# A post-norm decoder layer on one core: q and k as two float32r parts instead of three bfloat16 parts, heads on two row groups of TensorE

## The chip, the cores and the metric

One NeuronCore of a Trainium2 chip runs the whole layer in one launch. The metric is the device time of that launch in microseconds (us); smaller is better. The core's engines are named as the profile names them: PE is TensorE's matmul side, PEld its weight loads, DVE VectorE, ACT ScalarE, POOL GpSimd, SP the engine that issues most DMAs.

## The reference

16 sequences of 256 tokens with 256 channels pass through three sublayers, each followed by a residual sum and a LayerNorm without weights.

```
x = layernorm(x + attn(x))       # 16 heads of 16, token i sees i-8 .. i+8
x = layernorm(x + xattn(x, ctx)) # 16 heads of 16, keys = 77 of the context, then 256 own
x = layernorm(x + ffn(x))        # router, top 2 of 8 experts, silu(x Wg) * (x Wu) @ Wd, F = 1024
```

Both attentions are an exact softmax in float32: `softmax(q k^T / 4) v`, with the row maximum subtracted. The experts' sums are over float32 products too.

## The kernel before

The program is a row of five blocks, each with its own engine programs and a barrier behind it. Buffers carry the block's letter.

**a** (`project_first`): for each of 16 steps (one sequence a step, two sets of buffers in turn) PE computes q, k and v of the first attention in float32. ACT and DVE split q and k, and the context's keys, into three bfloat16 parts: ACT copies the high part (L247, L250), DVE subtracts it (`a_res`, L269, L273), ACT copies the middle part (L252, L255), DVE subtracts again (L276, L280). SP stores the parts and the values to HBM scratch. The values are stored with 16 ones behind the 16 values of each head.

**b** (`attention`, cross False): the banded attention, 16 steps. A head's score needs six of the nine products of parts. So `load_qk` puts 96 rows into `qs` and `ks` (q parts 1 2 3, 1 2, 1 against k parts 3, 2 3, 1 2 3 in matching order), one DMA per run of parts, three for q and three for k, for each half of the heads. A matmul over the 96 rows gives a head's score. Every head is scored twice. `maximum` (L548, L551) makes the scores of the next step's heads with queries on the partitions, into bank `sm`, and DVE takes the row maxima (`nm`, L899). POOL splits these into three bfloat16 parts (L1123 to L1126), PE turns them round, ACT drains them (`nmT`) and SP writes them as rows 96 to 98 of `qs`; `ks` has ones there. `scores` (L570, L573) makes the scores with keys on the partitions, over all 99 rows, so that the maximum is subtracted by the matmul, and ACT takes the exponential out of bank `st` (L792). In both, one matmul over 128 rows first writes the band's mask (identity times mask, 272 columns), and two matmuls of 136 columns each add the scores. `weigh` (L609) multiplies probabilities and values, four heads beside each other on 32 columns of the array each; the ones behind the values give the softmax's denominator. Then come the output projection with the residual (L638, L641), LayerNorm, a turn of x (L653), and q, k, v of the second attention (L661, L676), which ACT, DVE and POOL split into three parts again (POOL L1135, L1136).

**c** (`attention`, cross True): the same for the second attention without a mask. A maximum is one matmul of 333 columns (L545, 32 a step, in three banks), a score two of 256 (L567), and the context's 77 keys make a third bank `tl` (L584) with an exponential of its own (L796). PE runs its pieces in an order written out by hand in `step`; `more_maxima` puts the next step's maxima between them. Projection, logits (L684) and ranks of the router lie in that order too.

**e** (`experts`): 39 tiles of 256 rows, float32 as two float32r parts and three products, 256 columns each (L1319 to L1321, L1334 to L1336). At its start DVE plans the tiles, SP clears the rows behind each expert's tokens with zeros, and then loads the first tile.

**o** (`finish`): the last LayerNorm in eight rounds of 512 KB.

Engines wait for one another by semaphores; each engine runs its own program in order.

Of the kernel before, what the change touches and what calls it, by code (L numbers as in the profile page):

```python
# [10 lines left out]
P = 128  # L11
# [27 lines left out]
PLANES = {"q": [(0, 3), (0, 2), (0, 1)], "k": [(0, 3), (1, 3), (2, 3)]}  # L39
ROWS = 6 * D  # L40
# [79 lines left out]
def kept_at(b, plane):  # L120

    return 2 - plane if b else plane


def project_first(nc, hbm, kept):


    fp32, bf16 = mybir.dt.float32, mybir.dt.bfloat16
    ALU = mybir.AluOpType
    ctx = ExitStack()  # L130
    with ctx:
# [9 lines left out]
        res = sb("a_res", [P, 2, 2, KT * N])  # L141
        planes = sb("a_planes", [P, 2, 2, 3, KT * N], bf16)
        cres = sb("a_cres", [P, 2, KT * NCTX])
        cplanes = sb("a_cplanes", [P, 2, 3, KT * NCTX], bf16)
        vo = sb("a_vo", [P, 2, TT, H, 2 * D])
# [4 lines left out]
        ones_set = sem("a_ones_set")  # L150
        q_filled, k_filled, v_filled = sem("a_q_filled"), sem("a_k_filled"), sem("a_v_filled")
        high_ready, res_ready, mid_ready = sem("a_high_ready"), sem("a_res_ready"), sem("a_mid_ready")
# [6 lines left out]
        def _(sp):  # L159
            sp.dma_start(w[:], hbm["wqkv"].rearrange("(k p) n -> p k n", p=P)).then_inc(weights_loaded, 16)  # L160

            def load(st):
# [12 lines left out]
                if st.low == st.high == 3:  # L175
                    sp.wait_ge(stored[0], 64)
                    load_qk(sp, hbm, kept, False, 0, 0, 0)
# [3 lines left out]
            def store(st):  # L181
                for b, name in ((0, "q1"), (1, "k1")):
# [3 lines left out]
                                 planes[:, st.par, b].rearrange("p l (m t) -> p l m t", m=KT)  # L186
                                 ).then_inc(stored[st.par], 16)
                sp.dma_start(hbm["k2"][bass.ds(st.s, 1), :, :, N:].rearrange("a l (m p) t -> p (a l) m t", p=P),
                             cplanes[:, st.par].rearrange("p l (m t) -> p l m t", m=KT)
# [4 lines left out]
                             vo[:, st.par].rearrange("p t h d -> p t (h d)")).then_inc(stored[st.par], 16)  # L194
# [9 lines left out]
        def _(pe):  # L204
            pe.wait_ge(weights_loaded, 16)

            def project(st):
                pe.wait_ge(x_loaded[st.par], st.half * 32 + 32)
                if st.since(2):
                    pe.wait_ge(res_ready, st.s * 3 - 3)  # L210
                    pe.wait_ge(v_ready, st.s - 1)
# [17 lines left out]
        def _(act):  # L229
# [10 lines left out]
            act.wait_ge(ones_set, 1)  # L240

            def split(st):
# [4 lines left out]
                nc.scalar.copy(cplanes[:, st.par, kept_at(1, 0)], cT[:, st.par]).then_inc(high_ready, 1)  # L247
                for b, filled in ((0, q_filled), (1, k_filled)):
                    act.wait_ge(filled, st.s + 1)
                    nc.scalar.copy(planes[:, st.par, b, kept_at(b, 0)], ps[st.par][b][:]).then_inc(high_ready, 1)  # L250
# [6 lines left out]
                nc.scalar.copy(vo[:, st.par, :, :, 0:D],  # L257
                               ps[st.par][2][:].rearrange("p (t h d) -> p t h d", t=TT, h=H)).then_inc(v_ready, 1)
# [4 lines left out]
        def _(dve):  # L263
            nc.vector.memset(vo[:, :, :, :, D:], 1.0).then_inc(ones_set, 1)

            def split(st):

                dve.wait_ge(high_ready, st.s * 3 + 1)
                nc.vector.tensor_tensor(cres[:, st.par], cT[:, st.par], cplanes[:, st.par, kept_at(1, 0)],  # L269
                                        ALU.subtract).then_inc(res_ready, 1)  # L270
                for b in range(2):
                    dve.wait_ge(high_ready, st.s * 3 + (b + 2))
                    nc.vector.tensor_tensor(res[:, st.par, b], ps[st.par][b][:],  # L273
                                            planes[:, st.par, b, kept_at(b, 0)], ALU.subtract).then_inc(res_ready, 1)
                dve.wait_ge(mid_ready, st.s * 3 + 1)
                nc.vector.tensor_tensor(cplanes[:, st.par, kept_at(1, 2)], cres[:, st.par],  # L276
# [1472 lines left out]
```

## Time and profile before

| | us |
|---|---|
| three runs | 1707.85, 1719.63, 1707.9; median 1707.9 |
| the profiled execution | 1711.17, of which the span of instructions is 1709.4 |
| block a, first matmul to last | 9.6 to 124.4 |
| block b, first maximum to last score | 132.8 to 470.5 |
| block c, first maximum to last score | 498.2 to 937.8 |
| block e, from its first matmul of experts | 981.6 |

The profiled execution is 3.3 us above the median. Busy shares in the page are means over five blocks with different limits, so they are read block by block. A matmul's duration in the trace runs from its start to its end through the array and overlaps with the next; what a matmul costs in a dense stream is the distance between two starts.

### The profile page before, as it was taken

Reading aid. Unit: us, or ns where it says so; the run is one execution under the profiler, and the core shown is the slowest. Engines: PE = TensorE matmul, PEld = TensorE weight load, DVE = VectorE, ACT = ScalarE, POOL = GpSimd, SP = SyncE. Lnnn points to the kernel's source line nnn. Section 1 sums busy time; section 2 is a strip of 40 time slices with the busy share of each in tenths; the row PEclk is TensorE's granted clock in tenths of the full one; section 3 lists DMA queues with packets and bytes.
Section 4 is the critical chain, followed back from the end, with each engine's and each line's share of the span. In section 5 each row is a group of like instructions: output and inputs, shape, how many; then the busy total and the mean of one; then the engine's idle time right before and its main releaser. Section 6 shows DMA issues by size and latency. Waiting matters only on the chain. (4 is left out here: it accounts for less than half of the span.)

```text
span 1709.4 us, 39541 instructions
## 1 busy us (share of the span) xinstructions
PE 1527.6 (89%) x12700; PEld 1220.1 (71%) x12700; DVE 1099.8 (64%) x2639; ACT 836.9 (49%) x1646; POOL 817.3 (48%) x898
## 2 busy tenths in 40 slices
PE   6866999999969899999998299999999999999990
PEld 5754777777734444444444199999999999999990
DVE  3444666666546777887876377676676767676654
ACT  3442444444414545545456155555555555555544
POOL 2000222222310121222212288989898998989870
PEclk9996999999967989999999699999999999999995
DMA  9996788889842645645552267666675756566636
GB/s 225 263 269 130 173 195 189 206 191 191 194 126 65 184 117 132 150 121 139 136 121 70 89 235 238 191 222 208 202 228 192 234 178 239 188 223 207 212 83 203
DMA packets 224240, 305.93 MB, mean 179 GB/s; under 512 B 53680, under 2 KB 180656, under 8 KB 209200
## 3 DMA queue, kind: packets, MB, share of 16 engines
q1 hardware_dynamic: 208032, 283.97, 59.5%
q0 software_dynamic: 14304, 18.75, 5.3%
q10 hardware_dynamic: 1840, 2.41, 0.5%
q8 instruction: 34, 0.56, 0.1%
q14 instruction: 30, 0.25, 0.0%
HBM read 226.45 MB, written 77.82 MB: 178 GB/s over the span
## 5 line engine op out<-in xcount | busy, mean ns | idle before, releaser
L896 DVE TENSOR_REDUCE c_nm<-c_sm 128x1 f32<-128x333 f32 x512 | 241.7, 489 | 90.1 <-PE c_sm L545 87.4
L1507 POOL TENSOR_TENSOR e_wd<-wd_raw,e_wd 128x512 fp32r<-128x512 f32 x156 | 236.8, 1518 | 12.7
L792 ACT ACTIVATE c_pm<-c_st 128x512 f32<-128x512 f32 x256 | 139.5, 597 | 196.1 <-PE c_st L567 195.7
L1429 DVE TENSOR_TENSOR e_gu_lo<-gu_raw,e_gu_hi 128x1024 fp32r<-128x1024 f32 x156 | 205.7, 1319 | 46.1 <-ACT e_gu_hi L1349 46.1
L1349 ACT CAST e_gu_hi<-gu_raw 128x1024 fp32r<-128x1024 f32 x156 | 163.6, 1050 | 126.8 <-PE e_u L1321 110.5
L1449 DVE TENSOR_TENSOR e_h<-e_u,e_silu 128x512 f32<-128x512 f32 x156 | 107.3, 688 | 165.9 <-PE e_u L1321 163.5
L1493 POOL DMA_INDIRECT scratch_sum<-e_y,e_home x78 | 173.2, 2221 | 46.3 <-issue 25.1
L1334 PE MATMUL e_y<-e_wd,e_h_hi 128*128 128x256 f32 x624 | 179.6, 288 | 0.0
L1319 PE MATMUL e_g<-e_x_hi,e_gu_hi 128*128 128x256 f32 x624 | 175.4, 281 | 1.4 <-DVE e_x_lo L1434 1.4
L1336 PE MATMUL e_y<-e_wd,e_h_lo 128*128 128x256 f32 x624 | 176.3, 283 | 0.0
L545 PE MATMUL c_sm<-ks,qs 96*128 96x333 bf16 x512 | 162.2, 330 | 14.8 <-PEq L347 8.1
L1321 PE MATMUL e_g<-e_x_hi,e_gu_lo 128*128 128x256 f32 x624 | 175.2, 281 | 0.0
L1320 PE MATMUL e_g<-e_x_lo,e_gu_hi 128*128 128x256 f32 x624 | 175.1, 281 | 0.0
L1335 PE MATMUL e_y<-e_wd,e_h_hi 128*128 128x256 f32 x624 | 175.0, 281 | 0.0
L1319 PE MATMUL e_u<-e_x_hi,e_gu_hi 128*128 128x256 f32 x624 | 174.8, 280 | 0.0
L1320 PE MATMUL e_u<-e_x_lo,e_gu_hi 128*128 128x256 f32 x624 | 174.8, 280 | 0.0
L1321 PE MATMUL e_u<-e_x_hi,e_gu_lo 128*128 128x256 f32 x624 | 174.7, 280 | 0.0
L1123 POOL CAST b_nmp<-b_nm 128x32 bf16<-128x32 f32 x16 | 3.4, 210 | 345.9 <-DVE b_nm L899 345.9
L1454 DVE TENSOR_TENSOR e_h_lo<-e_h,e_h_hi 128x512 fp32r<-128x512 f32 x156 | 149.3, 957 | 2.7 <-ACT e_h_hi L1372 2.7
L899 DVE TENSOR_REDUCE b_nm<-b_sm 128x2 f32<-128x272 f32 x256 | 107.7, 430 | 52.6 <-PE b_sm L551 49.2
L1506 POOL CAST e_wd<-wd_raw 128x512 fp32r<-128x512 f32 x156 | 136.6, 876 | 5.0 <-DMA wd_raw<-in_wd 5.0
L792 ACT ACTIVATE b_pm<-b_st 128x272 f32<-128x272 f32 x256 | 92.5, 396 | 87.3 <-PE b_st L573 83.8
(201 smaller groups left out, 3879.5 us busy)
## 6 DMA issues: line engine op xcount, KB each, us to landing
gu_raw<-in_wg SPq DMA_DIRECT2D x39, 1024.0 KB, 6.8
gu_raw<-in_wu SPq DMA_DIRECT2D x39, 1024.0 KB, 9.7
wd_raw<-in_wd SPq DMA_DIRECT2D x39, 1024.0 KB, 4.8
va<-scratch_v SPq DMA_DIRECT2D x32, 512.0 KB, 6.8
qs<-scratch_q SPq DMA_DIRECT2D x64, 192.0 KB, 3.1
e_xs<-scratch_xs SPq DMA_DIRECT2D x39, 260.0 KB, 9.4
scratch_v<-a_vo SPq DMA_DIRECT2D x16, 512.0 KB, 5.9
qs<-scratch_q SPq DMA_DIRECT2D x64, 128.0 KB, 3.1
```

The lines of the kernel that those rows point to most:

```text
L792: nc.scalar.activation(pm[:, g % 2, h % HU], st_bank[e][:, 0:wide], ACT.Exp, scale=SCALE).then_inc(st_drained, 1)
L896: nc.vector.reduce_max(nm[:, st.par, n // TT, n % TT:n % TT + 1], sm_bank[n % sms][:, 0:NK], AX.X, negate=True).then_inc(sm_drained, 1)
L1319: nc.tensor.matmul(out, hi, x_hi[:, k], start=(k == 0), stop=False)
L1320: nc.tensor.matmul(out, hi, x_lo[:, k], start=False, stop=False)
L1321: last = nc.tensor.matmul(out, lo, x_hi[:, k], start=False, stop=(k == KT - 1))
L1334: nc.tensor.matmul(out, hi, wd[:, st.par, m, 0], start=(m == 0), stop=False)
L1335: nc.tensor.matmul(out, hi, wd[:, st.par, m, 1], start=False, stop=False)
L1336: last = nc.tensor.matmul(out, lo, wd[:, st.par, m, 0], start=False, stop=(m == FM - 1))
L1349: nc.scalar.copy(gu_hi[:, :, :, cut], gu_raw[:, st.par, :, :, cut]).then_inc(gu_high, 1)
L1429: nc.vector.tensor_tensor(gu_lo[:, :, :, cut], gu_raw[:, st.par, :, :, cut], gu_hi[:, :, :, cut], ALU.subtract).then_inc(gu_split, 1)
L1493: pool.indirect_dma_start(out=hbm["sum"], out_offset=bass.IndirectOffsetOnAxis(ap=home[:, st.par, t:t + 1], axis=0), in_=y[:, st.par, t], ...
L1507: nc.gpsimd.tensor_tensor(wd[:, st.par, cut, 1], wd_raw[:, cut], wd[:, st.par, cut, 0], ALU.subtract).then_inc(wd_split, 1)
```

## The change

q and k, and the context's keys, are kept as two float32r parts of 4 bytes (high, and the rest). Three of the four products are summed, so a head takes 48 rows (q parts 1 2, 1 against k parts 1, 1 2; `PLANES`, `ROWS`). Even heads lie on partitions 0 to 47, odd heads on 64 to 111 (`row_group`); the maxima, now two parts, are the two rows behind them, with ones in `ks`. HBM rows of q and k become 1 KB instead of 512 B; a half of the heads takes eight DMAs instead of six. In a and b the middle parts and their subtractions are gone (the `mid` copies of ACT, `a_res`, POOL's `low`). DVE writes the second part itself. Values are stored and loaded without ones, head fastest; the ones stand once in `va[..., C:]`, and a head's stationary operand is a strided view. The heads' matmuls go through `heads`. In c the maxima run even, odd, even, odd, and `scores_pair` replaces two calls of `scores`. Planning and clearing move from e's start to c's end (`plan`, `pad_regions`), and o reads and writes four rows of a token group as one run.

```diff
-PLANES = {"q": [(0, 3), (0, 2), (0, 1)], "k": [(0, 3), (1, 3), (2, 3)]}
-ROWS = 6 * D
+PLANES = {"q": [(0, 2), (0, 1)], "k": [(0, 1), (0, 2)]}
+ROWS = 3 * D
+LOADS = 8
+NKP = N + P
...
+def row_group(h):
+
+    return 64 * (h % 2), h // 2
...
-                act.wait_ge(res_ready, st.s * 3 + 1)
-                nc.scalar.copy(cplanes[:, st.par, kept_at(1, 1)], cres[:, st.par]).then_inc(mid_ready, 1)
-                for b in range(2):
-                    act.wait_ge(res_ready, st.s * 3 + (b + 2))
-                    nc.scalar.copy(planes[:, st.par, b, kept_at(b, 1)], res[:, st.par, b]).then_inc(mid_ready, 1)
...
+                    nc.vector.tensor_tensor(planes[:, st.par, b, 1], ps[st.par][b][:], planes[:, st.par, b, 0],
+                                            ALU.subtract).then_inc(low_ready, 1)
...
+        view = hbm[name + which].rearrange("s l (d g e) t -> s e (l d) g t", g=H // 2, e=2)
+        for e in range(2):
+            row = 64 * e
+            for lo, hi in PLANES[name]:
+                sp.dma_start(dst[row:row + (hi - lo) * D, par, gs, 0:n],
...
+            def heads(a, st, h, rows, lo, n):
+
+                at, g = row_group(h)
+                return a[at:at + rows, st.par, g, lo:lo + n].bitcast(fp32r)
...
-                h, t = (n // TT, n % TT) if cross else (n, 0)
+                h, t = (n // 4 * 2 + n % 2, n % 4 // 2) if cross else (n, 0)
...
+                    last = nc.tensor.matmul(out[:, 0:NK + 1], heads(qs, st, h, ROWS, t * P, P),
+                                            heads(ks, st, h, ROWS, 0, NK + 1), start=True, stop=True)
...
+                nc.tensor.matmul(out[:, 0:TT * WIN], identb[:], maskb[:], start=True, stop=False,
+                                 skip_group_check=True)
+                for c in range(TT):
+                    last = nc.tensor.matmul(
+                        out[:, c * WIN:(c + 1) * WIN], heads(ks, st, h, ROWS + 2, c * P, P),
+                        heads(qs, st, h, ROWS + 2, W0[c], WIN), start=False, stop=(c == TT - 1),
+                        skip_group_check=True)
...
+            def scores_pair(st, pair, c):
+
+                if pair == 0 and c == 0:
+                    pe.wait_ge(nm_loaded[st.par], st.half * 64 + 64)
+                for e in range(2):
+                    h = 2 * pair + e
+                    if c == 0 and (st.since(1) or pair >= 1):
+                        pe.wait_ge(st_drained, st.s * H + (h - 1))
+                    last = nc.tensor.matmul(st_bank[e][:, c * N:(c + 1) * N], heads(ks, st, h, ROWS + 2, c * P, P),
+                                            heads(qs, st, h, ROWS + 2, 0, N), start=True, stop=True)
+                    if c == TT - 1:
+                        last.then_inc(st_filled, 1)
...
-                    lhsT = va[0:kc, st.par, c, g * HU + j]
+                    lhsT = va[0:kc, st.par, c].rearrange("p (d h) -> p d h", h=H)[:, :, g * HU + j]
...
+            def pad_regions():
+
+                sp.wait_ge(zeros_set, 1)
+                zeros = kept["zeros"]
+                sp.dma_start(hbm["sum"][B * N:].rearrange("(t p) n -> p t n", p=P), zeros[:, :, 0:C]).then_inc(padded, 16)
+                sp.dma_start(hbm["xs"][SPARE:].rearrange("(t p) n -> p t n", p=P), zeros[:]).then_inc(padded, 16)
+                sp.wait_ge(tail_ready, 1)
+                for e in range(NE):
+                    row = sp.value_load(kept["tail_of"][0:1, e:e + 1], min_val=0, max_val=SPARE - TM)
+                    sp.dma_start(hbm["xs"][bass.ds(row, TM)].rearrange("(t p) n -> p t n", p=P), zeros[:]
+                                 ).then_inc(padded, 16)
+                sp.wait_ge(padded, (NE + 2) * 16)
...
-            def low(st):
-                for b in range(2):
-                    pool.wait_ge(res_ready, st.s * 2 + (b + 1))
...
-            return hbm[name].rearrange("b (t p) n -> p (b t) n", p=P)[:, part(i)]
+            return hbm[name].rearrange("b t n -> (b t) n").rearrange("(p i) n -> p i n", p=P)[:, part(i)]
```

In b the heads' matmuls keep their places in PE's order: one of 272 columns and two of 136 for each head. In c the order changes. PE of the kernel before, the projection of the last step between two score pairs and the pair behind it (`c_m` is the output projection, `c_sm` maxima, `c_st` scores, `c_tl` the context's scores):

```order
L638 MATMUL c_m<-resid,consts 128x256
L641 MATMUL c_m<-wp,c_on 128x256
L545 MATMUL c_sm<-ks,qs 128x333 x2
L641 MATMUL c_m<-wp,c_on 128x256
L545 MATMUL c_sm<-ks,qs 128x333
L567 MATMUL c_st<-qs,ks 128x256 x2
L545 MATMUL c_sm<-ks,qs 128x333
L567 MATMUL c_st<-qs,ks 128x256 x2
L545 MATMUL c_sm<-ks,qs 128x333
L584 MATMUL c_tl<-qs,ks 77x256 x2
```

The same place on PE after the change:

```order
L667 MATMUL c_m<-resid,consts 128x256
L670 MATMUL c_m<-wp,c_on 128x256
L567 MATMUL c_sm<-ks,qs 128x334 x2
L670 MATMUL c_m<-wp,c_on 128x256
L567 MATMUL c_sm<-ks,qs 128x334
L604 MATMUL c_st<-qs,ks 128x256 x2
L567 MATMUL c_sm<-ks,qs 128x334 x2
L604 MATMUL c_st<-qs,ks 128x256 x2
L615 MATMUL c_tl<-qs,ks 128x256 x2
```

Each `c_st` pair was one head's two halves and is now an even and an odd head's same half; the two maxima stand between the halves.

SP's queue from c's end into e before, with e's barrier at the branches:

```order
L473 DMA scratch_sum<-c_xn 128x2x256 x2
L347 UNCONDITIONAL_BRANCH
L1251 UNCONDITIONAL_BRANCH
L1263 DMA scratch_sum<-e_zeros 128x2x256
L1259 TENSOR_LOAD e_tail_of
L1259 ISA x2
L1260 ISA
L1260 DMA scratch_xs<-e_zeros 128x2x260
```

And after, where the rest of the clearing (seven more times the four rows that end in a DMA) stands before the branches:

```order
L475 DMA scratch_sum<-c_xn 128x2x256 x2
L493 DMA scratch_sum<-zeros 128x2x256
L494 DMA scratch_xs<-zeros 128x2x260
L497 TENSOR_LOAD tail_of
L497 ISA x2
L498 ISA
L498 DMA scratch_xs<-zeros 128x2x260
...
L340 UNCONDITIONAL_BRANCH
L1290 UNCONDITIONAL_BRANCH
L1292 DMA e_xs<-scratch_xs 128x2x260
```

The clearing moved ahead of the barrier, and the first tile's load is the first thing behind it.

## Rows read from the trace of the kernel before

**Rows 1.** Windows of a, b, c, e: us; busy PE, PEld, DVE, ACT, POOL; clock, DMA share.
```profile
20.00:120.00 100.00, 78.82 (x334) 65.27 (x334) 42.28 (x83) 44.62 (x97) 0.00 (x0) 0.94 1.08 262
160.00:460.00 300.00, 291.75 (x2919) 221.76 (x2918) 188.45 (x590) 135.20 (x361) 81.87 (x131) 1.00 0.86 186
520.00:930.00 410.00, 377.38 (x3120) 190.92 (x3119) 315.62 (x1139) 217.08 (x469) 90.44 (x145) 0.97 0.51 128
985.00:1650.00 665.00, 663.49 (x5621) 663.29 (x5621) 457.27 (x496) 368.12 (x570) 598.47 (x566) 1.00 0.64 210
```

**Rows 2.** Timeline of PE in b: start us, us, then the matmuls; weighing, dense heads.
```profile
310.63 0.67 PE L609 MATMUL b_pv<-b_pm,va 128*32 128x136 f32 x16
...
311.55 0.28 PE L548 MATMUL b_sm<-maskb,identb 128*128 128x272 bf16 x1
311.66 0.28 PE L551 MATMUL b_sm<-ks,qs 96*128 96x136 bf16 x2
311.78 0.28 PE L570 MATMUL b_st<-maskb,identb 128*128 128x272 bf16 x1
```

**Rows 3.** Timeline of PE in b: weighing on 32 columns between heads.
```profile
316.94 0.28 PE L551 MATMUL b_sm<-ks,qs 96*128 96x136 bf16 x2
317.15 0.44 PE L609 MATMUL b_pv<-b_pm,va 128*32 128x136 f32 x8
317.52 0.29 PE L548 MATMUL b_sm<-maskb,identb 128*128 128x272 bf16 x1
```

**Rows 4.** Timeline of PE's weight loads in c: those of the logits.
```profile
933.67 0.97 PEld L684 LDWEIGHTS c_m<-rw,c_xnT 128*128 128x128 f32 x8 [0.41 <-ACT c_xnT L810]
```

**Rows 5.** Timeline of PE in c: maxima between weighing, and weighing alone.
```profile
707.08 0.32 PE L545 MATMUL c_sm<-ks,qs 96*128 96x333 bf16 x1
707.32 0.64 PE L609 MATMUL c_pv<-c_pm,va 128*32 128x256 f32 x8
707.90 0.32 PE L545 MATMUL c_sm<-ks,qs 96*128 96x333 bf16 x1
...
941.83 1.07 PE L609 MATMUL c_pv<-c_pm,va 128*32 128x256 f32 x16 [0.46 <-DVE c_turned L907]
```

**Rows 6.** Timeline of PE in c: a maximum, one head's scores, a maximum.
```profile
702.32 0.30 PE L545 MATMUL c_sm<-ks,qs 96*128 96x333 bf16 x1
702.46 0.38 PE L567 MATMUL c_st<-qs,ks 99*128 99x256 bf16 x2
702.68 0.31 PE L545 MATMUL c_sm<-ks,qs 96*128 96x333 bf16 x1
```

**Rows 7.** Timeline of ACT in c: two pairs' first exponentials, with nothing waited for between.
```profile
702.88 1.09 ACT L792 ACTIVATE c_pm<-c_st 128x512 f32<-128x512 f32 x2 [2.54 <-PE c_st L567]
...
704.33 0.60 ACT L792 ACTIVATE c_pm<-c_st 128x512 f32<-128x512 f32 x1
```

**Rows 8.** Timeline of a: DVE's two subtractions of q and k in one step.
```profile
66.22 1.29 DVE L273 TENSOR_TENSOR a_res<-a_ps,a_planes 128x512 f32<-128x512 f32 x2 [0.17 <-ACT a_planes L250]
...
67.65 1.29 DVE L280 TENSOR_TENSOR a_planes<-a_res,a_planes 128x512 bf16<-128x512 f32 x2
```

**Rows 9.** Timelines of b's last split and of e's start.
```profile
488.96 0.69 DVE L967 TENSOR_TENSOR b_res<-b_m,b_planes 128x512 f32<-128x512 f32 x1 [1.29 <-ACT b_planes L820]
...
490.47 1.15 POOL L1136 TENSOR_TENSOR b_planes<-b_res,b_planes 128x512 bf16<-128x512 f32 x1
...
971.28 1.04 ACT L1349 CAST e_gu_hi<-gu_raw 128x1024 fp32r<-128x1024 f32 x1 [14.91 <-PEq L347]
...
976.14 0.39 SPq L1267 DMA_DIRECT2D e_xs<-scratch_xs  x1
```

**Rows 10.** Timeline of PE in c: one float32 matmul of 256 columns, which counts as two.
```profile
716.55 0.59 PE L641 MATMUL c_m<-wp,c_on 128*128 128x256 f32 x2
716.99 0.31 PE L545 MATMUL c_sm<-ks,qs 96*128 96x333 bf16 x1
```

More of the change, by code:

```diff
@@ L117, in link @@
         self.wait(apart)
-def kept_at(b, plane):
-    return 2 - plane if b else plane
+def row_group(h):
+    return 64 * (h % 2), h // 2
 def project_first(nc, hbm, kept):
-    fp32, bf16 = mybir.dt.float32, mybir.dt.bfloat16
+    fp32, fp32r = mybir.dt.float32, mybir.dt.float32r
     ALU = mybir.AluOpType
@@ L397, in attention @@
             base = kept["count"]
+            over = sb("over", [P, NE, LEVELS])
+            filled = sb("filled", [P, NE])
+            below = sb("below", [P, NE, NE])
+            ends = sb("ends", [P, NE])
+            skip = sb("skip", [P, NE])
+            past = sb("past", [P, NTILE, NE])
+            past2 = sb("past2", [1, NTILE, NE])
+            rowf = sb("rowf", [1, NTILE])
+            tailf = sb("tailf", [1, NE])
         else:
             w = kept["wx"]
[L400 to L402 removed]
+            planes = sb("planes", [P, 2, 2, KT * N], fp32r)
+            vo = sb("vo", [P, TT, C])
         st_bank = [bank(f"st{i}") for i in range(2)]
@@ L526, in _ @@
             store_x(last)
-            if not cross:
+            if cross:
+                pad_regions()
+            else:
                 store_projected(last)
@@ L544, in maximum @@
                 if cross:
-                    last = nc.tensor.matmul(out[:, 0:NK], qs[0:ROWS, st.par, h, t * P:(t + 1) * P],
-                                            ks[0:ROWS, st.par, h, 0:NK], start=True, stop=True)
+                    last = nc.tensor.matmul(out[:, 0:NK + 1], heads(qs, st, h, ROWS, t * P, P),
+                                            heads(ks, st, h, ROWS, 0, NK + 1), start=True, stop=True)
                 else:
@@ L582, in scores_context @@
                     pe.wait_ge(tl_drained, st.s * (H // 2) + pair)
-                for e in range(2):
-                    last = nc.tensor.matmul(tl_bank[0:NCTX, e * N:(e + 1) * N],
-                                            ks[:, st.par, pair * 2 + e, N:], qs[:, st.par, pair * 2 + e],
-                                            start=True, stop=True)
+                for i in range(2):
+                    h = pair // 2 * HU + pair % 2 + 2 * i
+                    last = nc.tensor.matmul(tl_bank[:, i * N:(i + 1) * N], heads(ks, st, h, ROWS + 2, N, P),
+                                            heads(qs, st, h, ROWS + 2, 0, N), start=True, stop=True)
                 last.then_inc(tl_filled, 1)
@@ L731, in step @@
                         turn_maxima(nxt)
-                    then(scores, st, 2 * pair)
-                    then(scores, st, 2 * pair + 1)
                     if cross:
+                        scores_pair(st, pair, 0)
+                        more_maxima()
+                        more_maxima()
+                        scores_pair(st, pair, 1)
                         scores_context(st, pair)
+                    else:
+                        then(scores, st, 2 * pair)
+                        then(scores, st, 2 * pair + 1)
                     if pair == 0:
```

306 lines of the change are left out of this document (119 added, 187 removed).

## The prediction

> **What bounds the kernel now.** I read the page's shares first and then windows of the blocks, because the shares are means. In b PE is busy 291.75 of 300 us at full clock, the 2.4 GHz level, with DVE at 188 and POOL at 82 [rows 1]: PE is the bound, with 2.75% of slack. In c it is busy 377 of 410, DVE 316: PE first, DVE not far behind, and some waits. In a the DMA share is 1.08 with PE at 79%: transfers and the loop through the two buffers set the pace. In e PE is full, and e's matmuls are untouched. So the question is what the change does to PE in b and c; what it takes from ACT, DVE and POOL there was beside PE's work.
>
> Then the timelines of PE, for the distance between starts. In b a head costs 0.23 us: 0.11 for the mask's 272 columns, 0.12 for the two matmuls of 136, so 0.06 each [rows 2]. That is dense: bfloat16's weight loads are wholly hidden. Wherever PE goes to weighing and back (32 columns of the array instead of all), more passes than columns explain. The two matmuls ahead of it take 0.21 instead of 0.12, so 0.09 on the way in. The eight weighing records take 0.37 to the next start [rows 3]; eight more of them lengthen the group from 0.44 to 0.67, which is 0.23 for eight [rows 2, 3], so 0.14 on the way out. A round trip costs 0.23 in b. In c it is the same: 0.24 after a maximum instead of its own 0.14 [rows 5, 6], and 0.58 to the next start against 0.43 for eight (1.07 less 0.64) [rows 5], so 0.10 and 0.15, together 0.25.
>
> **The change part by part, b.** Before, everything but the weighing and the turned maxima ran over all 128 rows of the array (96 and 99 rows count as such). After, the heads' matmuls stand on 48 or 50 rows of one half, and the mask's matmul stays on 128. In PE's order each head is mask, two, mask, two: one round trip between row arrangements for each head, 512 of them (256 maxima, 256 scores). No row shows what a change of rows costs; the nearest are those of columns. Bounds: nothing, and 0.25. I take the 0.23 of b's own rows, as both are the array's arrangement changing under a full stream: 512 x 0.23 = 118 us. It cannot be below nothing, since the columns streamed stay the same.
>
> The Trainium skill speaks against the change here: "TensorEngine Tiling (Array Packing)", Key Properties, says that going to another tiling mode, not only another tile, drains TensorE, and its list counts 64 rows as such a mode. No run here shows it for rows; the rows on columns agree that a drain has a price. By that sentence the 118 us are due, without it they are nothing.
>
> Weight loads in 4 bytes are the second term. Eight of the logits, 128 columns of float32 each and next to nothing to stream (8 columns), take 0.97 us, so 0.12 each [rows 4]. The first load of a head hides behind the mask (0.11), the second can only hide behind 0.06 of streaming: +0.055 a head, 28 us. Bounds: 0, if the load is hidden deeper, and 0.12 twice less 0.12, 61 us; I take 28, since e streams at 0.118 a matmul with a load for each (663.49 by 5621) [rows 1] and so hides one load behind one matmul of 256 columns. The strided weights of the weighing have no row at all: a load of 32 columns is short beside its matmul, I take nothing; if it doubled, a quarter of the logits' 0.12, 0.03, would go on top, at 2560 records and half of it exposed 38 us.
>
> PE's own idle time takes some of this up: 8.25 of 300 us, 9 over b. b: 118 + 28 - 9 = +137 us.
>
> POOL's two splits per step, ACT's and DVE's part of it and the halved pieces of the DMAs lie beside PE's work in b: nothing, as long as PE is the bound; it becomes more so. At b's end they show once: POOL's last operation ended at 491.6, DVE's subtraction at 489.65 [rows 9], of which the values' store, now last, gives back some: -1.5. The maxima's rows go by four DMAs instead of three, which only SP's queue sees: nothing.
>
> **c.** New are eleven changes of arrangement a step, where before all was on 128 rows: eight around the projection's four pieces, two around the turn of x, one behind the logits. Those around the weighing were there. 5.5 round trips x 0.25 x 16 = +22 us, bounds 0 and 22.
>
> Even beside odd may overlap. A pair's maxima cost 0.14 each and a head's two scores 0.22 [rows 6]. If weight loads follow one another at 0.12, a pair of maxima takes 0.24 instead of 0.28 or a bit more, and scores gain nothing: about 0.06 x 8 pairs x 16 steps = -8 us. If both matmuls and both loads run side by side, two maxima give back 0.14 and the four scores 0.22: 0.37 x 8 x 16 = -47. I take -8: e's pace shows loads that fill PEld as fully as PE (663.29 of 665) [rows 1], and ACT cannot follow in any case: three exponentials of a pair take 1.45 us (702.88 to 704.33) [rows 7], more than PE's 0.96 (two maxima, four scores and two of the context). The order has a price too: ACT's first exponential now waits for a pair's six matmuls instead of two, and behind the second exponential five matmuls of 0.12 stand against the context's exponential of 0.48, up to 0.1 x 8 x 16 = 13 us; ACT has half its time free [rows 1], so nothing, with 13 as the bound. c: +14.
>
> **a, e and the end.** In a the second subtraction and ACT's middle copies leave the loop: DVE's first pair ends at 67.51, its second at 68.94 [rows 8], 1.43 us, once in a loop of two steps, eight times: -11 at most. The bytes grow a little (four-byte parts, against values without ones), and the DMA engines are full [rows 1], so half: -6. At e's start the first tile's load came 4.9 us after ACT's first piece [rows 9] and needs no longer wait; but the clearing now holds up c's barrier, eight loads of a row number with a DMA. I take -1, bounds -5 and +4. The last block's pieces of 4 KB: -1.
>
> **Sum.** 137 + 14 - 1.5 - 6 - 1 - 1 = +141 on the execution's 1711.2, so 1852; the median lies 3.3 lower and rests on undisturbed runs, 1849. The switch is the one price that no row shows for rows rather than columns and is likelier to be a little under than over it, as half of the array stays as it was: with 0.21 it is 118 - 10, and I say **1840**. This case has its own range from 1780 (0.12 a round trip in b) to 1875.
>
> **Rivals.** *Changing rows is free.* A row group is then no more than a choice of partitions, and PE streams on. For it: the columns streamed and PE's order in b stay as they are. Against it: each round trip of columns costs 0.23. Then b pays loads alone, 28 - 9 = +19, c gains 8, the rest 9.5: 1711.2 + 1.5, from the median 1709; 1685 to 1725. It decides below 0.03 us a round trip.
>
> *Side by side.* Faster than before: changing rows is free and the two halves of the array work at once, loads too. Place: c's pairs, -47, of which ACT's 1.45 a pair leaves perhaps 35; b's second load is then hidden too. 1707.9 - 35 - 9.5 = 1663, to 1690. For it: PE leads in c; against it: ACT and DVE's 316 of 410 [rows 1] stand right behind. It decides when a pair of scores takes under 0.2 us instead of 0.22 twice. The Trainium skill's "TensorE: Matmul & The Clock Gate", Part 3, says that matmuls on different row groups run concurrently; no row here has two such matmuls.
>
> *Short float32r is slow.* e's float32r has 256 columns; b's would have 136. If they ran as float32 does, 0.44 for 256 columns [rows 10], a matmul of 136 takes 0.23 instead of 0.06: 0.17 x 1024 = +174 in b. Without the price of changing rows, 1707.9 + 174 - 9 - 8 - 9.5 = 1855; with it 1990. For it: nothing but that no row shows a short one; against: e's 0.118 is the price of its columns and no more.
>
> **How the numbers follow.** Forecast 0.50, free rows 0.25, side by side 0.13, slow float32r 0.12. About 1% (17 us) is what a measurement of this kernel tells from no change. Of the free-rows case 0.07 lies below 1691, 0.13 within 1%, 0.05 above. Faster 0.13 + 0.07 = 0.20, same 0.13, slower 0.50 + 0.05 + 0.12 = 0.67. The range from 1680 to 1880 leaves out most of side by side (0.10) and the upper half of slow float32r (0.06).
>
> **What would show it.** In b after: PE's starts from mask to the first of two, the second of two, the next mask; I expect 0.2, 0.12 and 0.15 to 0.2, a head at 0.5 and a step at 28 us instead of 20. In c: whether an even and an odd matmul start closer than 0.1, and 0.1 to 0.15 lost around each piece of the projection. In a: steps shorter by under half a microsecond. If mask and heads follow one another as before, the forecast is wrong in its largest term; if the three distances are right but b's step is not longer, PE was not b's bound.

## The result, and the profile after

The changed kernel takes 2215.74 us (median of four runs, 2214.06 to 2217.76) against 1709.81 for the kernel before (four runs, 1707.85 to 1719.63): the ratio is 1.294, with a 95% interval from 1.291 to 1.297. The forecast was 1840, from 1680 to 1880; the sign is right and the size is not.

First the same stretches as [rows 1], in the same columns:

```profile
20.00:110.00 90.00, 78.40 (x341) 65.23 (x340) 22.62 (x42) 25.62 (x57) 0.00 (x0) 0.97 1.01 295
160.00:740.00 580.00, 579.51 (x3027) 387.14 (x3028) 215.82 (x613) 151.54 (x379) 26.37 (x45) 0.74 0.35 96
800.00:1440.00 640.00, 618.85 (x3086) 334.63 (x3078) 322.09 (x1129) 217.16 (x466) 83.07 (x115) 0.53 0.29 76
1495.00:2155.00 660.00, 660.00 (x5593) 659.82 (x5592) 429.46 (x493) 370.98 (x568) 593.56 (x563) 1.00 0.64 208
```

PE is busy in all of b and 97% of c. DVE's 322 us in c are what they were (316), spread over more time. What is new stands behind the busy times: the granted clock is 0.74 in b and 0.53 in c, where it was 1.00 and 0.97. The page's slices say the same, busy PE above, clock below:

```profile
PE   6879999999999799999999999959999999999992
...
PEclk9955877686777855555555555669999999999996
```

Split by starts of rows in PE's timeline, where equal matmuls in turn make one row, in us of the two profiled executions:

| stretch | before | after | difference |
|---|---|---|---|
| start to b's first maximum | 132.6 | 121.8 | -10.8 |
| b, first maximum to last score | 337.9 | 621.1 | +283.2 |
| from there to c's first maximum | 27.7 | 26.2 | -1.5 |
| c, first maximum to last score | 438.9 | 677.3 | +238.4 |
| from there to e's first matmul of experts | 44.5 | 41.3 | -3.2 |
| e, first to last | 684.2 | 682.3 | -1.9 |
| from there to the end | 43.6 | 42.5 | -1.1 |

A step (start of the last row of scores less that of the first, masks included, by 16) went from 20.06 to 37.44 us in b and from 26.24 to 41.08 in c.

PE's timeline in b, answering to [rows 2], once at full clock and once at half:

```profile
327.81 0.29 PE L587 MATMUL b_st<-maskb,identb 128*128 128x272 bf16 x1
328.03 0.44 PE L590 MATMUL b_st<-qs,ks 50*128 50x136 f32 x2
328.41 0.29 PE L587 MATMUL b_st<-maskb,identb 128*128 128x272 bf16 x1
...
313.34 0.41 PE L587 MATMUL b_st<-maskb,identb 128*128 128x272 bf16 x1
313.68 0.69 PE L590 MATMUL b_st<-qs,ks 50*128 50x136 f32 x2
314.31 0.41 PE L570 MATMUL b_sm<-maskb,identb 128*128 128x272 bf16 x1
```

At full clock a head costs 0.22 from the mask to its two matmuls and 0.38 from there to the next mask, 0.60 together (0.59 in most) where it was 0.23. At half clock it costs 0.97. Windows of 4 us (PE alone, then clock and DMA) show what lies between:

```profile
304.00:308.00 4.00, 4.00 (x23) 1.00 0.96 286
308.00:312.00 4.00, 4.00 (x29) 0.70 0.02 6
312.00:316.00 4.00, 4.00 (x14) 0.50 0.09 22
...
324.00:328.00 4.00, 4.00 (x14) 0.66 0.00 0
328.00:332.00 4.00, 4.00 (x21) 1.00 0.00 0
```

PE is busy throughout. From 304 to 309 us it ran heads, mask and two matmuls in turn, and a first group of weighing; then the clock fell from 1.00, the level of 2.4 GHz, to 0.50, that of 1.2 GHz. From 324 to 327 it ran the 128-row matmuls of q's projection; then the clock was back:

```profile
324.18 3.22 PE L690 MATMUL b_m<-b_xnT,wx 128*128 128x256 f32 x8
```

In c, answering to [rows 6], one of the few places at full clock shows even and odd heads:

```profile
1050.47 0.42 PE L567 MATMUL c_sm<-ks,qs 48*128 48x334 f32 x1
1050.47 0.39 PE L604 MATMUL c_st<-qs,ks 50*128 50x256 f32 x1
1050.70 0.32 PE L567 MATMUL c_sm<-ks,qs 48*128 48x334 f32 x1
1050.73 0.28 PE L604 MATMUL c_st<-qs,ks 50*128 50x256 f32 x1
1050.85 0.32 PE L567 MATMUL c_sm<-ks,qs 48*128 48x334 f32 x1
1050.86 0.43 PE L604 MATMUL c_st<-qs,ks 50*128 50x256 f32 x2
```

A maximum on one row group and a score on the other start together, within 0.03 us. So row groups do work side by side. The Trainium skill's "TensorE: Matmul & The Clock Gate", Part 3, says that they do, and this trace agrees. Most of c looks like this instead, at half clock, answering to [rows 5]:

```profile
1010.12 1.09 PE L639 MATMUL c_pv<-c_pm,va 128*32 128x256 f32 x8
1011.13 0.65 PE L567 MATMUL c_sm<-ks,qs 48*128 48x334 f32 x1
1011.71 1.09 PE L639 MATMUL c_pv<-c_pm,va 128*32 128x256 f32 x8
```

The weighing, untouched but for its strided weights, takes 1.01 us to the next start instead of the 0.58 of [rows 5], and the logits' eight loads 1.78 instead of the 0.97 of [rows 4]. The lower clock is paid by every matmul in the stretch, also by those that the change leaves alone.

### The profile page after: what moved, and what is told of

Same layout as the page of the kernel before. It is cut to its first block and busy times, and to the rows that moved or that the text cites. A ratio compares the mean times of both kernels' runs of the same rounds, so it can differ in the third digit from the quotient of the medians.

```text
span 2212.4 us, 39324 instructions
## 1 busy us (share of the span) xinstructions
PE 2070.2 (94%) x12700; PEld 1542.7 (70%) x12700; DVE 1085.2 (49%) x2589; ACT 831.6 (38%) x1598; POOL 748.7 (34%) x772
## 3 DMA queue, kind: packets, MB, share of 16 engines
q10 hardware_dynamic: 1840, 2.41, 0.4%
## 5 line engine op out<-in xcount | busy, mean ns | idle before, releaser
L926 DVE TENSOR_REDUCE c_nm<-c_sm 128x1 f32<-128x333 f32 x512 | 247.2, 496 | 296.6 <-PE c_sm L567 296.1
L929 DVE TENSOR_REDUCE b_nm<-b_sm 128x2 f32<-128x272 f32 x256 | 112.8, 440 | 272.6 <-PE b_sm L573 271.2
L1486 POOL TENSOR_TENSOR e_wd<-wd_raw,e_wd 128x512 fp32r<-128x512 f32 x156 | 241.3, 1547 | 12.7
L567 PE MATMUL c_sm<-ks,qs 48*128 48x334 f32 x512 | 220.2, 574 | 6.7 <-PEq L340 6.0
L567 PEld LDWEIGHTS c_sm<-ks,qs 48*128 48x128 f32 x512 | 117.2, 291 | 145.8 <-DVE c_nm L926 88.5
L1411 DVE TENSOR_TENSOR e_gu_lo<-gu_raw,e_gu_hi 128x1024 fp32r<-128x1024 f32 x156 | 193.0, 1238 | 29.1 <-ACT e_gu_hi L1369 24.6
L826 ACT ACTIVATE b_pm<-b_st 128x272 f32<-128x272 f32 x256 | 100.1, 396 | 271.3 <-PE b_st L590 270.9
L604 PE MATMUL c_st<-qs,ks 50*128 50x256 f32 x512 | 165.5, 469 | 16.5 <-ACT c_pm L826 11.1
L1472 POOL DMA_INDIRECT scratch_sum<-e_y,e_home x78 | 162.8, 2087 | 44.5 <-issue 25.9
```

What stands on the lines that cost most here:

```text
L567: last = nc.tensor.matmul(out[:, 0:NK + 1], heads(qs, st, h, ROWS, t * P, P), heads(ks, st, h, ROWS, 0, NK + 1), start=True, stop=True)
L604: last = nc.tensor.matmul(st_bank[e][:, c * N:(c + 1) * N], heads(ks, st, h, ROWS + 2, c * P, P), heads(qs, st, h, ROWS + 2, 0, N), start= ...
L826: nc.scalar.activation(pm[:, g % 2, h % HU], st_bank[e][:, 0:wide], ACT.Exp, scale=SCALE).then_inc(st_drained, 1)
L926: nc.vector.reduce_max(nm[:, st.par, h, t:t + 1], sm_bank[n % sms][:, 0:NK], AX.X, negate=True).then_inc(sm_drained, 1)
L1411: nc.vector.tensor_tensor(gu_lo[:, :, :, cut], gu_raw[:, st.par, :, :, cut], gu_hi[:, :, :, cut], ALU.subtract).then_inc(gu_split, 1)
L1486: nc.gpsimd.tensor_tensor(wd[:, st.par, cut, 1], wd_raw[:, cut], wd[:, st.par, cut, 0], ALU.subtract).then_inc(wd_split, 1)
```

## The experiments

My theory after the first look, called "rows": matmuls over less than all rows lower the granted clock, and each change between 64 and 128 rows costs a drain. The rivals: short float32r matmuls or their loads are slow ("float32r"); the clock falls because of 4-byte data ("data"); the price is the changes alone, as the forecast had it. Each kernel but side ran once; the kernel before beside them took 1711.88 to 1737.65 us, so I compare by blocks of the trace. Blocks that are the same in several kernels show how far that carries: b's step is 37.44, 37.45 and 38.43 in after, one_group and order_before, c's 41.08, 41.46 and 40.88 in after, mask_half and mask_pairs. Each expectation says what its kernel leaves out. The table has the step of b and c as above, and the granted clock of a window inside each; before and after are the profiled executions, side's time is a median.

| kernel | us | b step | b clock | c step | c clock |
|---|---|---|---|---|---|
| before | 1711.17 | 20.06 | 1.00 | 26.24 | 0.97 |
| after | 2214.27 | 37.44 | 0.74 | 41.08 | 0.53 |
| all_rows | 1793.52 | 22.09 | 0.97 | 30.44 | 0.95 |
| mask_half | 1964.65 | 21.73 | 0.96 | 41.46 | 0.51 |
| one_group | 2297.64 | 37.45 | 0.74 | 46.24 | 0.51 |
| bf16_48 | 2043.48 | 29.52 | 0.80 | 37.08 | 0.59 |
| bf16_66 | 1772.19 | 20.49 | 0.97 | 29.46 | 0.79 |
| mask_half_one | 2098.30 | 25.37 | 0.86 | 46.24 | 0.51 |
| mask_pairs | 2148.92 | 33.50 | 0.78 | 40.88 | 0.53 |
| zero_pad | 1770.88 | 21.81 | 0.98 | 29.66 | 0.98 |
| order_before | 2225.99 | 38.43 | 0.72 | 40.66 | 0.51 |
| all_rows_order | 1736.03 | 21.58 | 1.00 | 27.41 | 0.99 |
| switch_only | 1846.14 | 26.34 | 0.97 | 26.51 | 0.96 |
| no_switch | 1745.96 | 20.51 | 1.00 | 26.23 | 0.97 |
| side | 1704.24 | 20.16 | 1.00 | 26.52 | 0.97 |

**all_rows.**

```diff
-                return a[at:at + rows, st.par, g, lo:lo + n].bitcast(fp32r)
+                return a[0:64 + rows, st.par, g, lo:lo + n].bitcast(fp32r)
```

> The changed kernel, but each head's matmul runs over all rows of the two groups (112 for a maximum, 114 for a score), so an even and an odd head give the sum of their two scores; the maximum is subtracted once. Everything else, loads and bytes too, stays. Theory 'rows' (half of the array's rows in use lowers TensorE's granted clock, and going between 64 and 128 rows costs a drain): both causes are gone, the granted clock is back over 0.95 in b and c, a head of b takes 0.23 to 0.30 us instead of 0.59 at full clock, a step of c 26 to 28 us instead of 41; in all 1690 to 1760 us. Rival 'float32r' (short float32r matmuls, or their loads of 4-byte weights, are slow, whatever the rows): a head of b stays at 0.5 to 0.6 us; 1900 us or more. Rival 'data' (the clock falls because of 4-byte data, not of rows): the clock stays at 0.5 to 0.75.

Windows of b and c, and a head of b in PE's timeline:

```profile
148.00:482.00 334.00, 330.70 (x2978) 283.36 (x2976) 206.76 (x602) 140.41 (x369) 26.10 (x45) 0.97 0.58 159
547.00:1014.00 467.00, 421.10 (x3072) 278.89 (x3072) 317.38 (x1124) 214.68 (x461) 83.21 (x115) 0.95 0.41 105
```

```profile
329.86 0.29 PE L571 MATMUL b_sm<-maskb,identb 128*128 128x272 bf16 x1
329.90 0.43 PE L574 MATMUL b_sm<-ks,qs 112*128 112x136 f32 x2
330.17 0.29 PE L588 MATMUL b_st<-maskb,identb 128*128 128x272 bf16 x1
```

The clock is back with the same 4-byte data, which refutes "data"; a head takes 0.31 us, which refutes "float32r" as the main cause and leaves it 0.08 a head (0.31 less 0.23). The total was outside what I expected, by c: 30.4 a step, not 26 to 28. That is taken up by the last pair of runs on c's order.

**mask_half.**

```diff
-                nc.tensor.matmul(out[:, 0:TT * WIN], identb[:], maskb[:], start=True, stop=False,
+                at = row_group(h)[0]
+                nc.tensor.matmul(out[:, 0:TT * WIN], identb[at:at + 64], maskb[at:at + 64], start=True, stop=False,
```

> The changed kernel, but in b the mask's matmul runs over the 64 rows of the head's own group instead of 128; the mask of the other 64 positions is left out. So mask and scores of a head have the same 64 rows, and nothing of their columns changes. Theory 'changing rows' as in the forecast: the price lies between mask and scores, so a head of b falls from 0.59 us at full clock to 0.25 to 0.30, some 150 us in all: 2050 to 2080 us, if the clock stays as it is. Theory 'clock': the clock of b stays at 0.74 or falls lower, towards the 0.53 of c, as the 128-row matmuls in it are fewer; with both, 2080 to 2200 us. Rival 'float32r': a head stays at 0.55 to 0.59 us at full clock; 2200 us or more. c stays at 41 us a step by all.

b's step fell to 21.73, more than I expected (the total is below every range), and its clock rose to 0.96 with fewer rows in use than before, against my theory's "stays or falls". PE's timeline shows what may be one cause, and mask_half_one tests it: a maximum and a score of two heads now run side by side:

```profile
331.82 0.29 PE L571 MATMUL b_sm<-maskb,identb 64*128 64x272 bf16 x1
331.83 0.29 PE L589 MATMUL b_st<-maskb,identb 64*128 64x272 bf16 x1
331.86 0.31 PE L574 MATMUL b_sm<-ks,qs 48*128 48x136 f32 x1
331.87 0.31 PE L592 MATMUL b_st<-qs,ks 50*128 50x136 f32 x1
```

**one_group.**

```diff
-    return 64 * (h % 2), h // 2
+    return 0, h // 2
```

> The changed kernel, but the odd heads' matmuls read the even heads' rows 0 to 49, so that all of a step's heads lie on one row group; loads and bytes stay (odd heads' scores are those of the even ones). If matmuls of two row groups run side by side, c loses that: at its half clock a step goes from 41 us to 44 to 48, 2260 to 2330 us in all. If they only follow one another, nothing changes: 2216 us within 10. In b mask, score, mask, score alternate in any case, so its head stays at 0.59 us at full clock by both.

c's window:

```profile
800.00:1520.00 720.00, 709.38 (x3081) 420.05 (x3080) 324.38 (x1129) 219.36 (x463) 83.14 (x115) 0.51 0.25 68
```

A step of c takes 46.24: side by side is worth 5.2 us a step, 83 us over c at its half clock (0.51 here against 0.53 is in that). b's step is the same to 0.01 us.

**bf16_48** (the same cut in all the heads' matmuls).

```diff
-                    last = nc.tensor.matmul(out[:, 0:NK], qs[0:ROWS, st.par, h, t * P:(t + 1) * P],
-                                            ks[0:ROWS, st.par, h, 0:NK], start=True, stop=True)
+                    last = nc.tensor.matmul(out[:, 0:NK], qs[0:48, st.par, h, t * P:(t + 1) * P],
+                                            ks[0:48, st.par, h, 0:NK], start=True, stop=True)
```

> The kernel before, with three bfloat16 parts and no row groups, but its heads' matmuls run over the first 48 of their 96 and 99 rows; half of the products and the subtracted maximum are left out. Loads, bytes, order and columns stay. Theory 'rows': the clock of b and c falls to 0.5 to 0.75 and a head of b takes 0.45 to 0.6 us at full clock instead of 0.23; 2050 to 2200 us. If rows set only the clock and not the price of a change: a head stays at 0.23 at full clock, 0.46 at half; 1900 to 2100 us. Rivals 'float32r' and 'data': nothing changes, 1700 to 1715 us.

Both parts of the theory hold in bfloat16, with none of the change's other edits, though b's clock of 0.80 fell less than I expected and the total lies 7 us under its range. c's window, and b at full clock:

```profile
690.00:1255.00 565.00, 555.57 (x3014) 248.65 (x3007) 320.32 (x1109) 218.20 (x448) 89.21 (x145) 0.59 0.36 92
```

```profile
330.85 0.29 PE L570 MATMUL b_st<-maskb,identb 128*128 128x272 bf16 x1
331.07 0.29 PE L573 MATMUL b_st<-qs,ks 48*128 48x136 bf16 x2
331.30 0.29 PE L570 MATMUL b_st<-maskb,identb 128*128 128x272 bf16 x1
```

A head takes 0.45 us against 0.23, so 0.22 for a round trip.

**bf16_66** (48 becomes 66 in the same places).

> The kernel before, its heads' matmuls over the first 66 of their 96 and 99 rows: few rows, but more than 64, so that nothing lies on one row group and no arrangement changes (a part of the products and the subtracted maximum are left out). Theory 'rows in use': the clock falls with the rows, to 0.6 to 0.85 in b and c, 1850 us or more, while a head of b stays at 0.23 us at full clock. Theory 'arrangement' (only the 64-row arrangement and its drains lower the clock): nothing changes, clock 0.97 to 1.00, 1700 to 1720 us.

Windows of b and c:

```profile
162.00:469.00 307.00, 299.95 (x2942) 226.56 (x2941) 190.64 (x596) 136.59 (x363) 81.88 (x131) 0.97 0.85 183
536.00:987.00 451.00, 433.42 (x3053) 210.23 (x3049) 314.17 (x1121) 214.29 (x457) 90.41 (x145) 0.79 0.46 116
```

Few rows alone lower the clock of c, with no row group and no new change of arrangement: 0.79 with 66 rows, against 0.97 with 96 and 99. With 48 rows it is 0.59, but those bring c's new changes of arrangement too. In b, where masks and projections over 128 rows lie between, 66 rows take only 0.03, far less than I expected, and the total lies between the two theories.

**mask_half_one** (mask_half and one_group together).

> The kernel mask_half with all heads on the rows of the even ones: in b neither a change between 64 and 128 rows within the heads nor two row groups at a time. mask_half had a clock of 0.96 in b with both. Theory 'drains' (b's clock falls where PE stands still at each change): the clock of b stays over 0.93 and a step at 22 to 24 us. Theory 'rows in use' (it stayed up since two groups were at work at once): the clock of b falls to 0.55 to 0.8, a step takes 27 us or more. c as in one_group, 46 us a step, by both.

A clock of 0.86 and a step of 25.37 lie between the two. With fewer rows than the changed kernel and no changes between heads b keeps a higher clock than its 0.74; with the rows and without side by side it has a lower one than mask_half. So few rows lower b's clock without any change between heads, but not to 0.74, and side by side is what held mask_half's at 0.96.

**mask_pairs.**

```diff
-                        then(scores, st, 2 * pair)
-                        then(scores, st, 2 * pair + 1)
+                        for h in (2 * pair, 2 * pair + 1):
+                            for part in range(2):
+                                scores(st, h, part)
+                                following_maximum(lambda a, b: maximum(a, b, part), st, n)
+                            n += 1
```

(Part 0 of each is its waits and its mask, part 1 its two matmuls.)

> The changed kernel, nothing left out, but where a score and a maximum follow each other in b, both masks come first and then both heads: about half of the changes between 128 and 64 rows, the same matmuls. Theory 'changing rows': about 240 round trips of 0.28 us less, 67 us at full clock, 80 to 95 at b's clock of 0.74; 2120 to 2140 us. If fewer drains also let the clock of b rise: 2050 to 2110 us. If the price lies in the matmuls and not between them: 2216 us within 10.

It takes 67 us less than the changed kernel, 63 of them in b: the price lies between the matmuls. The saving is that of full clock, so the total is 9 us above the range that I gave; the clock of b rose by 0.04 only.

**zero_pad** (one_group, with rows 64 to 113 zero and within every matmul).

```diff
-                return a[at:at + rows, st.par, g, lo:lo + n].bitcast(fp32r)
+                return a[0:64 + rows, st.par, g, lo:lo + n].bitcast(fp32r)
...
-        for e in range(2):
+        for e in range(1):
             row = 64 * e
```

> The changed kernel with all heads on the rows of the even ones, and the matmul padded with zeros to 112 and 114 rows: rows 64 to 113 are cleared once and never loaded (the odd heads' loads are left out, odd heads get the even ones' scores). If the clock goes by the rows an instruction covers, it is as in all_rows, 0.95 to 0.97, 1780 to 1800 us. If it goes by the rows that hold data other than zero, the clock falls as far as in one_group, 0.5 to 0.6 in c and 0.74 to 0.85 in b, without changes of arrangement: 1950 us or more.

```profile
537.00:991.00 454.00, 410.21 (x3069) 273.24 (x3070) 317.96 (x1126) 215.91 (x461) 83.44 (x115) 0.98 0.29 79
```

That is c's window: the clock is 0.98. Rows of zeros hold it as rows of data do, and a step of c takes 29.66 instead of one_group's 46.24, with the same heads' data in the matmuls. The total lies 9 us under its range.

**order_before** and **all_rows_order** (the order of c as before, on row groups and on all rows).

```diff
-                        scores_pair(st, pair, 0)
-                        more_maxima()
-                        more_maxima()
-                        scores_pair(st, pair, 1)
+                        then(scores_head, st, 2 * pair)
+                        then(scores_head, st, 2 * pair + 1)
```

> The changed kernel with the order of c as it was: a head's two scores one behind the other, one maximum behind each head, two maxima of one head in turn; even and odd alternate less. If the new order is what brings two row groups to work side by side, a step of c goes from 41.1 us towards one_group's 46.2: 2240 to 2300 us. If side by side comes from scores against maxima of other heads anyway, a step stays at 40 to 42 us: 2200 to 2230. If the order's waits for ACT cost more than side by side gives back: under 40 us, 2150 to 2195.

> The kernel all_rows with that same order of c: nothing can run side by side there, so what is left of the order is its waits. all_rows has a step of 30.4 us in c against 26.2 of the kernel before. If the order's price is the forecast's bound, 13 us, a step falls to 29.6, 1780 us; if the order explains most of the 4.2 us, to 27 or 28, 1735 to 1755; if the 4-byte weight loads explain all, it stays at 30.4, 1793 within 5.

On all rows the old order takes 27.41 a step instead of 30.44: the new order costs 3.03 us a step, 48 over c, with a clock of 0.95 against 0.99 in it (b, the same in both, differs by 0.5 a step). Most of the cause is seen in PE's timeline of all_rows, where nothing stands between two pairs:

```profile
711.41 0.40 PE L605 MATMUL c_st<-qs,ks 114*128 114x256 f32 x2
711.65 0.40 PE L616 MATMUL c_tl<-qs,ks 114*128 114x256 f32 x2
712.38 0.87 PE L605 MATMUL c_st<-qs,ks 114*128 114x256 f32 x2 [0.33 <-ACT c_pm L827]
713.09 0.47 PE L568 MATMUL c_sm<-ks,qs 112*128 112x334 f32 x2
```

The next pair's first score waits 0.33 us for ACT's exponential, and its second waits again, for the odd head's: 0.71 from 712.38 to the maxima behind, where two matmuls alone take 0.24 (711.41 to 711.65). On row groups the old order takes 0.4 us a step less than the new one, while b, which is the same in both kernels, differs by 1.0: no difference that these two runs can tell. PE waits for ACT's exponentials there too, 10.5 us of 640 with the new order and 1.2 of 635 with the old, but no price of the order shows in the changed kernel.

**switch_only** and **no_switch** (the latter with 66 for 48).

```diff
+                    nc.tensor.matmul(out[:, 0:8], qs[0:48, st.par, h, 0:P], ks[0:48, st.par, h, 0:8],
+                                     start=False, stop=False, skip_group_check=True)
```

> The kernel before, with one small matmul more for each head of b, between mask and scores: 48 rows and 8 columns, so that the array's arrangement changes twice for each head while nearly all columns still stream over 96 to 128 rows (the small one adds to the scores of 8 columns). Theory 'changing rows': 512 round trips of 0.22 us, +113 us, a head of b at 0.45 to 0.5 us instead of 0.23 at full clock. If standing still in the changes lowers the clock by itself, b's clock falls from 1.00 to 0.75 to 0.9 and 20 to 60 us come on top: 1840 to 1900 us. If only the rows of the streamed columns count, it stays over 0.95: 1815 to 1835 us.

> The same with 66 rows in the small matmul, so that no arrangement changes: the price of the small matmul and its weight load alone. About 0.05 us a head, 25 us; 1725 to 1745, with b's clock at 1.00 by every theory.

PE's timelines in b, switch_only first:

```profile
311.23 0.28 PE L548 MATMUL b_sm<-maskb,identb 128*128 128x272 bf16 x1
311.44 0.18 PE L550 MATMUL b_sm<-ks,qs 48*128 48x8 bf16 x1
311.55 0.29 PE L553 MATMUL b_sm<-ks,qs 96*128 96x136 bf16 x2
311.69 0.28 PE L572 MATMUL b_st<-maskb,identb 128*128 128x272 bf16 x1
```

```profile
311.29 0.28 PE L548 MATMUL b_sm<-maskb,identb 128*128 128x272 bf16 x1
311.41 0.17 PE L550 MATMUL b_sm<-ks,qs 66*128 66x8 bf16 x1
311.44 0.28 PE L553 MATMUL b_sm<-ks,qs 96*128 96x136 bf16 x2
311.56 0.28 PE L572 MATMUL b_st<-maskb,identb 128*128 128x272 bf16 x1
```

A head takes 0.46 against 0.27, all of it in getting into and out of the 48 rows. b, from first maximum to last score, is 438.9 against 344.9 us: 94 us for 512 round trips, 0.18 each, the clock's part included. The clock goes from 1.00 to 0.97 only: changes alone hardly touch it, where few rows and changes together bring b to 0.80 (bf16_48). The whole times of these two runs hold an e some 24 us longer than the kernel before's (708 against 684 us). In no_switch PE waits 9.5 us there for DVE's `e_h_lo`, for which the kernel before never waited; the rest, and the cause, stay open.

**side** (the kernel before with the parts of the change that leave q and k alone).

> The kernel before with the parts of the change that leave q and k alone: values stored and loaded without ones and weighed through a strided view, planning and clearing at c's end, o's rows in runs of four. From the two traces: 3 us at e's start, 3.5 us at the end, 0 to 5 us in a by fewer bytes; 0 to 8 us lost where strided weights are loaded. 1690 to 1705 us against 1708, the version that could beat both. Rival: the strided weights cost as much as the rest gives, 1708 within 5.

Nine runs take 1700.08 to 1706.95, median 1704.24, against 1711.88 for fourteen of the kernel before: a ratio of 0.995, from 0.993 to 0.997. It is the one version that beats both kernels, by half a per cent. b's first maximum comes at 129.1 us instead of 132.6, and e's first matmul 40.2 us behind c's last scores instead of 44.5. The end gives 0.9 (42.7 instead of 43.6) where I had read 3.5 out of the two traces. Strided weights cost little: a load of 32 columns takes 149 ns instead of 109, and the steps grow by 0.10 in b and 0.28 in c, 6 us in all if all of that is theirs.

## Why the prediction was wrong

**The step that failed** is in the first part: "in b PE is busy 291.75 of 300 us at full clock". From there every price was taken at full clock, and the sum has no term for what the change does to the clock. It was read in the rows as a fact of the stretch, not as something that the matmuls in it set. The forecast had +137 us for b and +14 for c; measured are +283 and +238, at a clock of 0.74 and 0.53 instead of 1.00 and 0.97. Matmuls over few rows lowered it: c's clock is 0.79 with 66 rows and nothing else new (bf16_66), and with the heads on 48 and 50 rows it is 0.51 (one_group), but 0.98 when the same rows are padded with zeros (zero_pad).

The Trainium skill's "TensorE: Matmul & The Clock Gate", Part 1, tells of a clock that falls when PE stands idle. These traces do not agree that this is all: in c PE was busy 96% of bf16_66's window at 0.79 (433.42 of 451 us), and only 92% and 90% at 0.97 and 0.98 (377.38 of 410 before [rows 1], 410.21 of 454 in zero_pad), so the measurement decides.

**What the clock took.** In b a head costs 0.36 more (0.59 less 0.23), and 32 of them make a step of 31.6 at full clock. It is 37.4, so the clock took about 94 us over b. That is an estimate; from all_rows it comes out close: its step is 15.35 shorter than the changed kernel's, 32 round trips of 0.28 are 8.96 of that, and the other 6.4 a step are 102 us. In c, all_rows to the changed kernel is 10.6 us a step, 170 us over c, with side by side's 83 already taken off and with c's few changes in it; without side by side it is 16.6 a step, 265 us (one_group less zero_pad). No run parts those changes from the clock, since c's stretches hardly ever lie at full clock.

**Changing rows, b.** The mechanism was right. A round trip was taken at 0.23 and then 0.21. It measured 0.18 in bfloat16 (switch_only, 94 us; the forecast's 118, then 108), 0.22 by bf16_48, and 0.28 with float32r's own heads (0.59 less all_rows' 0.31), so in the changed kernel itself, at full clock, 143 us. The first distance, 0.22, was forecast as 0.2; the rest, 0.38, as 0.27 to 0.32. The Trainium skill's "TensorEngine Tiling (Array Packing)", Key Properties, has a change of mode drain TensorE. switch_only and no_switch agree: going to 48 rows and back has a price, 0.18 us, and going to 66 rows has none of it.

**float32r's loads, b.** The forecast was 28 less PE's idle 9, so 19; all_rows_order and all_rows measure 24 and 32 us over b, with some 2 of strided weights in them and, in all_rows, a clock of 0.97. That is near, and a little over. In c these loads had no price in the sum; all_rows_order's step there is 1.17 longer than before, 19 us over c, of which side's 0.28 a step are the strided weights.

**The order of c** was costed at nothing, with 13 us as the bound, because "ACT has half its time free". It costs 48 us where nothing runs side by side, and none that shows in the changed kernel. A free half of ACT's time says nothing of a bank that is wanted back at once.

**Side by side** was taken as -8 with a bound of -47, and is worth 83 us at half clock; what it is worth at full clock no run shows. So the rival's mechanism exists; its condition, that changing rows is free, does not, and the forecast's reason against it (loads that fill PEld) was wrong.

**Strided weights** were taken as nothing, with a bound of 38 us; in side they are 6 at most.

**a, e and the end.** The forecast for a was -6, half of what DVE's second subtraction seemed to give, because the bytes were said to grow. Measured are -10.8 to b's first maximum. From the first to the last row of a's matmuls it is 113.3 before, 107.3 in side and 100.6 after, so 6.0 for the values and 6.7 for the parts. b's end was forecast as -1.5 and measured -1.5; that it agrees to a tenth is luck, since other kernels with that same end take 24.7 to 26.2 us there. e's start was -1, and measured -3.2: SP's first tile load stands at 1482.29 us and ACT's first piece at 1482.30, instead of 4.9 apart [rows 9], so the first matmul comes 5.4 us behind ACT's piece instead of 10.3, and the stretch ahead of it is 1.7 longer. The end was -1, and measured -1.1.

**The rivals.** Free rows fell with switch_only. Short float32r fell with all_rows: 0.08 a head, not 0.34. None of the three had the clock in it.

## What to carry to other kernels

Before matmuls are cut to fewer rows, put TensorE's clock into the sum: the granted clock in a window belongs to the matmuls that ran in it, and when it falls, every other matmul there pays too. Matmuls over 48 or 50 rows that alternate with 128-row matmuls paid 0.18 to 0.28 us for each round trip here. Long runs of one arrangement save that but do not save the clock (mask_half_one, 0.86 in b and 0.51 in c); padding with rows of zeros did both, at 0.98. It does not make the change pay: the padded kernel takes 1770.88 us, the kernel before beside it 1737.65. Where an engine waits for a buffer, its neighbour's free time is no cover; ask how soon that buffer is wanted again.

## What the runs showed of the hardware

- The granted clock can fall while PE is hardly ever idle: 0.53 in c with PE busy 97% of the time. With the same order of c it was 0.97 for heads over 96 and 99 rows, 0.79 for 66, and 0.59 for 48, where changes of arrangement come in too.
- Rows of zeros count like rows of data: 0.98 with 48 to 50 of 112 to 114 rows loaded (zero_pad), 0.95 with both heads' rows loaded (all_rows).
- Changes of arrangement alone lower it little: in b 0.97 for changes at 96 and 99 rows (switch_only), as for 66 rows without new changes (bf16_66). Both together gave 0.80 (bf16_48), with rows that are also fewer, 48.
- In b two row groups at work at once held it better than one: 0.96 (mask_half) against 0.86 (mask_half_one). In c they did not: 0.53 (after) against 0.51 (one_group).
- Why these add up in this way the runs don't settle.
